# Moving ten gate products and the up weights' load of the first MLP tile into the last Mamba tile

**Trace summary.** One profiled execution on the slowest core, in us unless ns is written; L12 is line 12 of the kernel. 1 busy time (PEld: TensorE's weight loads), 2 busy tenths in 40 slices (PEclk: granted clock), 3 DMA queues, 4 the chain that ended last, 5 costly groups with the idle time before them and its releaser, 6 DMA issues.

```text
span 993.7 us, 18054 instructions
## 1 busy us (share of the span) xinstructions
PE 796.0 (80%) x5408; PEld 714.2 (72%) x5408; DVE 805.8 (81%) x3851; ACT 431.3 (43%) x1116; POOL 137.8 (14%) x283
## 2 busy tenths in 40 slices
PE   5799999999985789999999999999999999221000
PEld 4678788777863679999999899999899898210000
DVE  6888798798887345578899798998899889889986
ACT  6445565565555434231325423714623633516322
POOL 2213222222122000100102001100110120201010
PEclk9899999999998789999999999999999999755555
DMA  8001011011102745422313313132242132000000
GB/s 334 31 19 64 22 43 63 29 34 42 43 1 85 277 132 168 128 58 62 105 56 107 96 57 104 55 128 75 65 134 59 55 121 61 1 22 22 0 22 21
DMA packets 34149, 74.57 MB, mean 75 GB/s; under 512 B 4112, under 2 KB 6800, under 8 KB 33552
## 3 DMA queue, kind: packets, MB, share of 16 engines
q1 hardware_dynamic: 34064, 73.58, 22.7%
HBM read 57.31 MB, written 16.25 MB: 74 GB/s over the span
## 4 chain that ended last, share of the span: by engine, by line
PE 43%; DVE 13%; ACT 4%; issue 3%; DMA 2%; POOL 1%; SPq 0%; POOLq 0%; ACTq 0%; DVEq 0%
PE bank L2001 27%; PE bank L2033 13%; ACT prod L1940 2%; PE bank L2052 2%; DVE colv L1538 1%; DVE colv L1541 1%; DVE rowv L1531 1%; DVE pm L1544 1%; DMA down_lo_scr<-dn_lo 1%; DVE pm L1534 1%; DVE rowv L1528 1%; PE bank L2042 1%; DMA dn_raw<-in_down_w 1%; DVE mix L1657 1%; DVE th L1345 1%
## 5 line engine op out<-in xcount | busy, mean ns | idle before, releaser
L2001 PE MATMUL bank<-h_hi,gate_hi 128*128 128x256 f32 x448 | 128.4, 287 | 6.0 <-DVE h_lo L1320 6.0
L2001 PE MATMUL bank<-h_hi,up_hi 128*128 128x256 f32 x448 | 128.5, 287 | 4.1 <-DVE up_lo L1309 4.1
L2001 PE MATMUL bank<-h_hi,up_lo 128*128 128x256 f32 x448 | 127.7, 285 | 0.0
L2001 PE MATMUL bank<-h_lo,up_hi 128*128 128x256 f32 x448 | 127.6, 285 | 0.0
L2001 PE MATMUL bank<-h_lo,gate_hi 128*128 128x256 f32 x448 | 127.2, 284 | 0.0
L2001 PE MATMUL bank<-h_hi,gate_lo 128*128 128x256 f32 x448 | 127.2, 284 | 0.0
L1888 ACT ACTIVATE th<-bank 128x256 f32<-128x256 f32 x112 | 43.0, 384 | 171.1 <-PE bank L2001 170.9
L1895 ACT CAST g_hi<-th 128x256 fp32r<-128x256 f32 x112 | 45.4, 405 | 132.1 <-DVE th L1345 132.0
L997 PE MATMUL bank<-u_hi,win_hi 128*128 128x256 f32 x320 | 98.3, 307 | 4.6 <-ACT dt_h L480 3.2
L2001 PEld LDWEIGHTS bank<-h_hi,gate_hi 128*128 128x128 f32 x448 | 86.0, 192 | 10.6 <-DVE h_lo L1320 6.4
L2033 PE MATMUL bank<-dn_hi,g_hi 128*128 128x512 f32 x224 | 91.1, 407 | 0.2 <-DVE g_lo L1353 0.2
(11 more groups left out here) (215 smaller groups left out, 2139.1 us busy)
## 6 DMA issues: line engine op xcount, KB each, us to landing
dn_lo<-down_lo_scr SPq DMA_DIRECT2D x98, 256.0 KB, 2.7
x_t<-in_x SPq DMA_DIRECT2D x8, 512.0 KB, 4.4
h_scr<-h SPq DMA_DIRECT2D x8, 512.0 KB, 2.6
h2t_scr<-h2t SPq DMA_DIRECT2D x8, 512.0 KB, 2.7
h_first<-h2t_scr SPq DMA_DIRECT2D x8, 512.0 KB, 3.9
hm<-h_scr SPq DMA_DIRECT2D x8, 512.0 KB, 3.6
xs<-in_x SPq DMA_DIRECT2D x8, 512.0 KB, 4.5
out<-mix SPq DMA_DIRECT2D x16, 256.0 KB, 2.6
```

The source lines that it names most:

```text
L2001: ins = t_.matmul(bank[q][:, 0:TA], wv[:, j, k * P:k * P + P], hv[:, m % 2, k, :], start=(n == 0), stop=(n == 3 * KD - 1))
```

**Old kernel.**

| | us |
|---|---|
| median of 3 runs (lowest, highest) | 992.95 (992.66, 994.24) |
| profiled execution, its own time | 995.54 |
| its span | 993.7 |
| TensorE busy | 796.0 (80%) |
| VectorE busy | 805.8 (81%) |
| ScalarE busy | 431.3 (43%) |
| GpSimd busy | 137.8 (14%) |

**Computes.**

```python
# x: (2, 1024, 512)
def block_a(x):
    h = x + mamba2(rmsnorm(x, ln1_w), ...)          # chunks of 128 tokens, state carried along
    h2 = rmsnorm(h, ln2_w)
    return h + silu(h2 @ gate_w.T) * (h2 @ up_w.T) @ down_w.T      # 512 -> 1792 -> 512

def block_b(x):                                      # per token: n = 4 streams of C = 128
    xn = rms_normalized(x)
    H_res = sinkhorn_log(xn @ W_res.T + base)        # 4x4, 50 iterations
    H_pre, H_post = softmax(xn @ W_pre.T + ...), softmax(xn @ W_post.T + ...)
    H_res = (1 - g) * I + g * H_res
    y = einsum('btnc,btn->btc', streams, H_pre) @ W_branch
    return einsum('btij,btjc->btic', H_res, streams) + einsum('btc,btn->btnc', y, H_post)

x = x + layernorm(block_a(layernorm(x)))
x = x + layernorm(block_b(layernorm(x)))
```

**Change tried.** Twelve (`EARLY`) gate results get a buffer of their own, and ten (`HEAD`) of the first tile's gate products are run among the last Mamba tile's products, in banks 2 and 3; the other four stand ahead of the first MLP step. The first h2 tile is loaded and split, and the up weights are loaded, in the last Mamba tile. The buffers are laid out anew so that these live across both program blocks, and the wait for the last h2 store at the end of the first block is dropped there. The planner takes 2.95 us for each of the first 13 steps and 4.4 us for a later one (4.25 us for all before), has other costs for its pieces, runs pieces that are not Sinkhorn steps from a list `front` before the list `wide`, and for the last tile (`NA - 1`) before the Sinkhorn chains too; output slots are given in the order of mixing and no longer by block number. The diff, cut:

```diff
+EARLY = 12
+HEAD = 10
...
+        def mlp_product(t_, i, out, w_hi, w_lo, signal):
+            m, j = divmod(i, NJ)
+            n = 0
+            for k in range(KD):
+                for wv, hv in ((w_hi, h2_hi), (w_lo, h2_hi), (w_hi, h2_lo)):
+                    ins = t_.matmul(out, wv[:, j, k * P:k * P + P], hv[:, m % 2, k, :],
+                                    start=(n == 0), stop=(n == 3 * KD - 1))
+                    n += 1
+            ins.then_inc(signal, 1)
...
-                    sp.wait_ge(a_out, 32 * (NA - 1))
+                    sp.wait_ge(a_out, 32 * (NA - 2))
                     sp.wait_ge(ip_done, NA * NPAIR)
-                    for uu in range(2):
-                        sp.dma_start(h2_first[:, uu, :, :], h2t_scr[uu]).then_inc(h2_in[uu], 16)
+                    sp.dma_start(h2_first[:, 0, :, :], h2t_scr[0]).then_inc(h2_in[0], 16)
+                    sp.wait_ge(h0_ready, NA * CA)
+                    sp.wait_ge(u_ready, NA * CA)
+                    for i, (j0, j1) in enumerate(UP_LOADS):
+                        sp.dma_start(up_raw[:, j0:j1, :], up_w[:, j0:j1, :]).then_inc(ur_in[i], 16)
+                    store(NA - 2)
+                    sp.dma_start(h2_first[:, 1, :, :], h2t_scr[1]).then_inc(h2_in[1], 16)
                     store(NA - 1)
-                    sp.wait_ge(a_out, 32 * NA)
...
+                    def early_silu(i):
+                        act.wait_ge(gate_done, i + 1)
+                        a.activation(th_early[:, i, :], b_gate[i % 2][:, 0:TA], ACT.Silu).then_inc(th_ready, 1)
...
+                    def early_gates(i0, i1):
+                        for i in range(i0, i1):
+                            if i == 0:
+                                pe.wait_ge(zs_ready, NA * 2)
+                                pe.wait_ge(hl_ready, 2)
+                            if i > 1:
+                                pe.wait_ge(th_ready, i - 1)
+                            pe.wait_ge(glo, i + 1)
+                            mlp_product(t_, i, b_gate[i % 2][:, 0:TA], gate_hi, gate_lo, gate_done)
...
-                    body(NA - 1, 1, True, False)
-                    out_proj(NA - 1, 1)
-                    h2_transpose(NA - 1)
+                    m = NA - 1
+                    scan_in(m, 1, 0, False)
+                    out_proj(m - 1, 1)
+                    scan_out(m, 0)
+                    h2_transpose(m - 1)
+                    scan_in(m, 1, 1, False)
+                    early_gates(0, 2)
+                    out_proj(m, 0)
+                    scan_out(m, 1)
+                    early_gates(2, 6)
+                    out_proj(m, 1)
+                    early_gates(6, 8)
+                    h2_transpose(m)
+                    early_gates(8, HEAD)
...
-            BEAT = 4.25
-            LAST = NI * BEAT
+            BEAT, SHORT = 4.4, 2.95
+
+            def begins(w):
+                return min(w, NJ - 1) * SHORT + max(0, w - NJ + 1) * BEAT
+
+            LAST = begins(NI)
...
+                        def piece(entries):
+                            for entry in list(entries):
+                                if entry[0] <= now[0]:
+                                    cost = next(entry[1], 0)
+                                    if cost == 0:
+                                        entries.remove(entry)
+                                    if cost:
+                                        now[0] += cost
+                                        return True
+                            return False
+
+                        if front and front[0][2] == NA - 1 and piece(front):
+                            return True
                         for entry in chains:
...
-                    gate(0)
+                    for i in range(HEAD, NJ):
+                        gate(i)
                     up(0)
                     for w in range(NI):
-                        start, third = w * BEAT + 0.1, BEAT / 3
+                        start, third = begins(w) + 0.1, (begins(w + 1) - begins(w)) / 3
                         if w > 0:
                             down(w - 1)
                         streams_work(start, start + third)
-                        if w + 1 < NI:
+                        if NJ <= w + 1 < NI:
                             gate(w + 1)
```

More of the change, by code:

```diff
@@ L130, in mamba_mlp_mhc @@
         banks = [whole.enter_context(nc.psum_tensor(f"bank{i}", [P, 512], F32)) for i in range(8)]
-        with ExitStack() as st:
+        b_gate = banks[2:4]
+        sg = sb(whole, "sg", [P, 4])
+        UP_LOADS = [(0, 1), (1, 2), (2, 4), (4, 8), (8, NJ)]
+        ur_in = [sem(f"up_load{i}_done") for i in range(len(UP_LOADS))]
+        hh_ready = sem("h2_hi_ready")
+        hl_ready = sem("h2_lo_ready")
+        gate_done = sem("gate_product_done")
+        th_ready = sem("gate_silu_ready")
@@ L136, in mamba_mlp_mhc @@
+        b_su = sem("b_setup_steps")
+        with ExitStack() as head:
             with nc.sbuf_tensor("h2_first", [P, 2, KD, TA], F32) as h2_first:
                 pass
-            win_hi = sb(st, "win_hi", [P, KD, 2 * NPAIR * P], F32R)
+            h2_lo = sb(head, "h2_lo", [P, 2, KD, TA], F32R)
+            h2_hi = sb(head, "h2_hi", [P, 2, KD, TA], F32R)
+            up_lo, up_raw = over_raw(head, "up", [P, NJ, KD * P])
+            sb(head, "first_x_place", [P, CA, D])
+            th_early = sb(head, "th_early", [P, EARLY, TA])
@@ new lines, in h2_split_high, with h2_split_low @@
+        def h2_split_high(a, m):
+            for k in range(2):
+                a.copy(h2_hi[:, m % 2, 2 * k:2 * k + 2, :], h2_first[:, m % 2, 2 * k:2 * k + 2, :])\
+                    .then_inc(hh_ready, 1)
+        def h2_split_low(dve, v, m):
+            for k in range(2):
+                dve.wait_ge(hh_ready, m * 2 + k + 1)
+                v.tensor_tensor(h2_lo[:, m % 2, 2 * k:2 * k + 2, :], h2_first[:, m % 2, 2 * k:2 * k + 2, :],
+                                h2_hi[:, m % 2, 2 * k:2 * k + 2, :].bitcast(F32), ALU.subtract)\
+                    .then_inc(hl_ready, 1)
@@ new lines, in mlp_product @@
+        def mlp_product(t_, i, out, w_hi, w_lo, signal):
[7 more added lines that the diff above has]
+            ins.then_inc(signal, 1)
+        with ExitStack() as st:
+            win_hi = sb(st, "win_hi", [P, KD, 2 * NPAIR * P], F32R)
+            win_lo, win_raw = over_raw(st, "win", [P, KD, 2 * NPAIR * P])
+            u_hi = sb(st, "u_hi", [P, KD, TA], F32R)
+            u_lo = sb(st, "u_lo", [P, KD, TA], F32R)
+            u = sb(st, "u", [P, CA, D])
+            x_t = sb(st, "x_t", [P, 2, CA, D])
+            h = sb(st, "h", [P, CA, D])
+            h2t = sb(st, "h2t", [P, KD, TA])
@@ L306, in _ @@
                         load_x(b * 2 + 5, 1)
-                    for m in range(NA - 4, NA - 1):
+                    for m in range(NA - 4, NA - 2):
                         store(m)
-                    sp.wait_ge(a_out, 32 * (NA - 1))
+                    sp.wait_ge(a_out, 32 * (NA - 2))
                     sp.wait_ge(ip_done, NA * NPAIR)
-                    for uu in range(2):
-                        sp.dma_start(h2_first[:, uu, :, :], h2t_scr[uu]).then_inc(h2_in[uu], 16)
+                    sp.dma_start(h2_first[:, 0, :, :], h2t_scr[0]).then_inc(h2_in[0], 16)
[5 more added lines that the diff above has]
+                    sp.dma_start(h2_first[:, 1, :, :], h2t_scr[1]).then_inc(h2_in[1], 16)
                     store(NA - 1)
-                    sp.wait_ge(a_out, 32 * NA)
                 @block.gpsimd
@@ L631, in _ @@
                         body(b * 2 + 2, 0, True, True)
-                    body(NA - 1, 1, True, False)
-                    y_high(NA - 1, 1)
-                    square_sum(NA - 1, 1)
-                    h2t_copy(NA - 1)
+                    m = NA - 1
+                    y_high(m - 1, 1)
+                    tok_major(m, 0)
+                    exp_cs(m, 0)
+                    x_times_d(m, 1, 0)
+                    gate_high(0, 2)
+                    decays(m, 0)
+                    x_weighted(m, 0)
+                    square_sum(m - 1, 1)
+                    act.wait_ge(h2_in[0], 16)
+                    h2_split_high(a, 0)
+                    gate_high(2, 5)
+                    h2t_copy(m - 1)
+                    tok_major(m, 1)
+                    exp_cs(m, 1)
+                    y_high(m, 0)
+                    x_times_d(m, 1, 1)
+                    decays(m, 1)
+                    x_weighted(m, 1)
+                    early_silu(0)
+                    early_silu(1)
+                    gate_high(5, 8)
+                    square_sum(m, 0)
+                    early_silu(2)
+                    early_silu(3)
+                    y_high(m, 1)
+                    early_silu(4)
+                    early_silu(5)
+                    gate_high(8, 11)
+                    square_sum(m, 1)
+                    early_silu(6)
+                    early_silu(7)
+                    gate_high(11, NJ)
+                    h2t_copy(m)
```

(181 more changed lines are left out.)

108 lines of the change are left out of this document (36 added, 72 removed).

**Predicted.** TensorE was taken to bound the kernel from 355 us to the last MLP product, with VectorE alone running behind it; 993 - 24.4 (moved products, waits) + 6 (charge) - 4 (VectorE's new order) = 971 us, range 956 to 985.

**Outcome.** Change in run time: -1.4%.

The changed kernel takes 980.72 us (median of four runs, 978.44 to 982.57) beside 993.6 us for the kernel before on the same chip: a ratio of 0.9863, 95% interval 0.9849 to 0.9878, 12.9 us faster. That is inside the predicted range (956 to 985), with a gain of little more than half of the 22 us of the forecast. The profiled executions have spans of 993.7 us before and 979.5 us after.

A forecast was written before the change was run, and what follows sets the result against it.

The forecast's parts named there:

- the 22 us of the forecast: Whole kernel: the predicted gain, from 993 us to 971 us.
- the first tile's steps of 2.9 us: First MLP tile: VectorE has room for steps of 2.9 us instead of 4.26, so tile 0 ends about 18 us earlier.
- that charge of 6 us: Last Mamba tile and first MLP tile: 6 us lost to shared ScalarE and VectorE and the down weights' three-slot ring.
- 24.4 us at most: Last Mamba tile and first MLP tile: 14.3 us of moved gate products plus waits of 6.0 and 4.1 us saved.
- the two longest waits: Between the blocks: TensorE's waits of 6.0 us for h_lo and 4.1 us for up_lo, targeted by earlier split and load.
- 4.1 us of waiting for up_lo: Between the blocks: TensorE's 4.1 us wait for up_lo, targeted by loading the up weights earlier.
- The filled waits: Last Mamba tile: ten gate products, 14.3 us, run where TensorE waits for that tile's chain.
- 4 us of the tail: Tail, where VectorE idles 15 of 74 us: its new order, with longer planned steps and last tile first, saves 4 us.
- The feared loss: VectorE's new order delays the last tile's chain or leaves TensorE waiting, giving back 18 us: about 1000 us; slower, chance 0.07.

**Why the prediction was right in direction and too high in its gain.**

**The main cause of the gain.** Ten gate products, 14.3 us of TensorE's work, left the first MLP tile's steps for TensorE's waits in the last Mamba tile, and the up weights were loaded and the first h2 tile split before the steps began. From the start of the last Mamba tile (its first scan transpose) to the 15th MLP step (the first `silu * up` of the second MLP tile) the kernel took 114.8 us and now takes 103.9 us: 10.8 us of the 14.2 us by which the profiled span is shorter (12.9 us in the timed runs). This stretch before, and then after (from:to, length, busy PE, PEld, DVE, ACT, POOL, granted TensorE clock, DMA share, GB/s):

```profile
287.17:401.94 114.77, 90.22 (x546) 78.56 (x545) 60.06 (x124) 52.42 (x117) 8.86 (x9) 0.88 0.44 148
287.72:391.65 103.93, 87.73 (x546) 74.29 (x545) 57.99 (x124) 52.68 (x116) 8.15 (x9) 0.97 0.45 149
```

TensorE stood idle for 24.55 us of it before and for 16.20 us after, 8.35 us less: 10.3 us less ahead of the first step and 2.0 us more in the 14 steps. The other 2.49 us are a shorter busy time for the same 546 matmuls, at a mean granted clock of 0.97 for 0.88; how much of them the clock gives was not separated.

The gain hangs on both moves. With all gate products run behind the Mamba tile again the kernel took 991.44 us, and with the up load put back behind it 987.62 us, for 980.72 us with both moved and 993.6 us before (994.09 us beside the two kernels with one step back). So taking either back costs 10.7 or 6.9 us, together more than the whole gain. In the traces the stretch up to the 15th step is then 115.2 and 113.8 us; the second of these executions was 2.95 us slower than its kernel's median, so there a few us of the saving may be left. The first is not the early up load's worth by itself, as its steps are bound by the DMA queue of the next paragraph just as in the changed kernel (48.6 us for 14, in which the queue waited 31.5 us in 11 turns for landings). An early up load with gate and up products taking turns as before was not run, and the early split of h2, with which TensorE's wait of 6.0 us for h_lo went, was not taken back alone.

**The part that was missed: the first tile's steps of 2.9 us.** The prediction took a step of the first tile to fall from 4.26 us to 2.9 us once its gate product was gone, because VectorE had room for it, and charged 6 us for the last Mamba tile and the down weights' ring of three slots together. But the 14 steps took 48.2 us, 3.44 us each. What binds them is neither TensorE nor VectorE but the order of one DMA queue: store the low down weights, wait 3.3 us until they have landed, issue the refill, then issue the next store, 3.75 us a turn. With the next store issued ahead of that wait the steps took 41.5 us and the kernel 974.33 us. So the mis-sized term is that charge of 6 us. The prediction had 24.4 us at most for the gate products and the two longest waits; the stretch gained 10.8 us, so 13.6 us were lost in the changed kernel. The queue's order made 6.8 us of that (103.9 us for 97.1), more than had been charged for everything, and the last Mamba tile, 44.3 us to the end of its transposes for 38.7, another 5.6 us.

With the queue reordered the stretch is 17.7 us shorter than before (97.1 us for 114.8), beside the 18.4 us (24.4 - 6) of the prediction. That these come so close is in part luck: TensorE's busy time there is 4.3 us shorter (85.88 us for 90.22), which was no term of the prediction.

The queue's turn could be read from the trace of the kernel before. From 330 to 403 us its queue waited for these landings as follows (total, times, longest):

```profile
SPq L1753 <- DMA down_lo_scr<-dn_lo: 49.1, 13, 12.5
```

Without the longest that is 3.05 us each. There it held nobody up: the steps of 4.26 us outlast the turn, and TensorE ran for all 20 us from 380 to 400 us. The Trainium skill ("DMA: Bandwidth & Descriptors", section on the anatomy of one DMA) says that DMA engines themselves never wait on a semaphore; the wait sits on the issuing sequencer ahead of the dispatch. The trace agrees: the next store was issued at 358.46 us, only after the wait for the former one's landing had ended at 358.04 us.

**The load's collision.** The prediction named 4.1 us of waiting for up_lo as the up load's price. In the kernel before that is about what it cost: its steps 1 to 15 took 63.9 us, and 14 of 4.26 us are 59.6. Beside the early gates it cost more, the 6.9 us above; in the traced execution TensorE waited 10.0 us for up_lo, for 3.9 us with the load moved too. Where it strikes is the queue's first turn: in the kernel before, the first store of low down weights was issued at 337.10 us and the refill waiting for it at 350.14 us, 13 us later, behind the up weights, and VectorE stood idle for 7.77 us ahead of a dn_lo at 353.94 us, with up_lo behind it.

**The filled waits.** That the last Mamba tile would give TensorE room was right, and what it cost nearly the whole charge. Between 300 us and the tile's last transposes TensorE waited 11.9 us before (7.1 for y_lo, 4.8 for h and h2) and 5.9 us after, and the tile takes 5.6 us longer from its start to the end of these transposes.

**The plan.** The prediction expected 4 us of the tail from VectorE's new order. From the 15th step to the end the changed kernel is 3.9 us shorter, 6.3 us gained behind the last step and 2.4 us lost ahead of it. With only the former plan put back the kernel took 982.81 us, 2.1 us more than the changed one, with intervals that overlap; the trace shows what was exchanged, 4.0 us of steps for 6.1 us of tail. So the size was near, but the plan's own share of it is about half. Of the other 1.8 us, 1.6 lie in the 97 steps, which with the former plan take 446.1 us for 447.8 before; why was not tried.

**The feared loss.** VectorE's order leaving TensorE waiting did come in a small form: the 97 steps from the 15th took 450.2 us for 447.8, and in them TensorE waited 5.8 us for xs and ybr of VectorE, which it did for 0.4 us before and not at all with the former plan put back. That is nowhere near giving the gain back.

**What to carry to other kernels.**

When a bound stage is made shorter, look for the next bound also in what is no compute engine: here the turn of a DMA queue that stores, waits for the landing and then loads was 3.75 us, and it stayed hidden as long as the step, at 4.26 us, was longer than the turn. In a queue, put the issue that needs nothing ahead of the wait. And two moves can hang on each other: taking back either cost 10.7 or 6.9 us of a gain of 12.9 us. So test them by taking one back from the whole.

**What was not expected of the hardware.**

The granted clock of TensorE between 310 and 340 us had a mean of 0.66 before, with TensorE busy 15.16 of 30 us; with the gate products in the waits it was 0.89, with 24.88 us busy. Of its two levels (1.2 and 2.4 GHz) the slow one held less of the stretch: with its waits filled, the engine ran at the faster one for more of the stretch. The rows before and after, in the columns as above:

```profile
310.00:340.00 30.00, 15.16 (x71) 13.06 (x71) 15.35 (x27) 11.28 (x23) 2.48 (x3) 0.66 0.38 128
310.00:340.00 30.00, 24.88 (x162) 22.55 (x163) 12.36 (x23) 12.92 (x30) 2.18 (x3) 0.89 0.18 63
```
